# First expert layer of a two-layer transformer block: weighing and adding an expert's output on VectorE instead of ScalarE and GpSimd

## The chip, the cores and the metric

The kernel runs on one core of a Trainium2 chip. A core has TensorE (matmuls; PE in the profile, its weight loads PEld), VectorE (DVE), ScalarE (ACT), GpSimd (POOL) and SyncE (SP, which issues transfers). Each engine takes its own instructions strictly in order and meets the others only at semaphores, so an instruction that waits holds up everything behind it on its engine. The metric is the device time of one execution in microseconds (us).

## The reference

Four batches of 512 tokens of 128 numbers go through six blocks: expert layer 0, attention 0, expert layer 0 again, expert layer 1, attention 1, expert layer 1 again. Each block normalises its input and adds its output to `x`. The change lies in the two calls of expert layer 0, where all eight experts run on every token and the routing weights are applied to all eight, none is skipped:

```
w = _routing_weights(x, Wr, temperature)          # (b, t, 8)
gate = jnp.einsum('btd,edi->beti', x, Wg)
up = jnp.einsum('btd,edi->beti', x, Wu)
h = jax.nn.silu(gate) * up
e_out = jnp.einsum('beti,eid->betd', h, Wd)
out = jnp.einsum('bte,betd->btd', w, e_out)       # x = x + 0.5 * out
```

## The kernel before

The 2048 tokens are 16 tiles of 128, in four groups of four tiles (512 tokens). `x` stays in SBUF. One call of `ffn0` runs 32 steps: step s is group s // 8 and expert s % 8. The first call is the first block. The second call (`srt` is set) also prepares expert layer 1, which sorts tokens by their experts: the 16 steps of its shared part (`srt.tensor_gate_up`, `srt.tensor_down`) follow the 32 without a break, and between the steps run the sorting pieces of each group (`vector_group`).

In each step TensorE makes gate and up (three matmuls each, L404 to L406) for step s+1, then the four matmuls of `down(s)` (L1324) for step s. ScalarE makes the silu of gate (`sg`, L1204), VectorE the product with up (`hidden`, hT, L1237), which `down` reads. Before the change ScalarE then multiplies each of the four 128x128 results by its tokens' routing weight (`scale`, `ys`, L1196), and a 128x512 add brings `ys` into `x` (`add`, L1122): on GpSimd in all but the last step of the first call and for the first 12 steps of the second, on VectorE for the rest.

What stands around the steps is placed by hand: tables of step numbers (`statistics_at`, `normalise_at`, `routed_at`, ...) say at which step each engine's code takes a piece of the normalisation (bn_stats L197, L200, L202; the power -1/2 on GpSimd, L208; normalise, L215), of the routing (`FFN0.route`, L309 to L345), or of the sorting. The sorting of group g ends with `rows` on VectorE (L505 to L507, which writes `row_of`). On that GpSimd starts the group's 16 scattered writes to DRAM (`pool_dispatch`, L455), and between two of them it makes the power for the next group's normalisation. SyncE starts expert layer 1's tile loads (L713) when the last `down` is done and all 64 of these writes have landed.

Of the kernel before, what the change touches and what calls it, by code (L numbers as in the profile page):

```python
# [7 lines left out]
F32 = mybir.dt.float32  # L8
# [3 lines left out]
ALU = mybir.AluOpType  # L12
ACT = mybir.ActivationFunctionType
AX = mybir.AxisListType.X
P = 128
# [17 lines left out]
def build(nc, a, out):  # L33
    B, S, D = a["x"].shape
# [3 lines left out]
    GW = 4 * P  # L38
# [3 lines left out]
    with ExitStack() as ctx:  # L42
# [4 lines left out]
        def signal(name, step=1):  # L47
            return Signal(ctx.enter_context(nc.semaphore(name)), step)
# [207 lines left out]
        w_high_ready, w_low_ready = signal("w_high_ready"), signal("w_low_ready")  # L256
        scaled_done, wtab_ready, sorted_low_ready = signal("scaled_done"), signal("wtab_ready"), signal("sorted_low_ready")
        gate_done, up_done, down_done = signal("gate_done"), signal("up_done"), signal("down_done")
# [149 lines left out]
        class Sorted:  # L408
# [225 lines left out]
            def tensor_down(self, s, experts):  # L634
                g, e = divmod(s - self.first, SHARED)
                PE.wait_ge(*hidden_done(s + 1))
                if e == 0 and g > 1:
                    PE.wait_ge(*shared_added(g - 1))
                elif e == 0 and self.first:
                    PE.wait_ge(*scaled_done(self.first - 1 + g))  # L640
                for j in range(4):
                    last = PE.matmul(bank[4 + g % 2][:, j * P:(j + 1) * P], hT[s % 2][:, j * P:(j + 1) * P], experts[e].w[:, 2, :],  # L642
                                     start=e == j == 0, stop=e == j == SHARED - 1, skip_group_check=True)
                last.then_inc(*down_done.inc)
# [433 lines left out]
        def ffn0(updated, outer, norm, srt=None, following=None):  # L1078
# [5 lines left out]
            experts = kept + [Expert(f"{n}_{name}", inner) for n in range(4, 12 if srt else 8)]  # L1084
            ys = [sb(f"ys{p}_{name}", [P, GW], F32, inner) for p in range(2)]
            fresh = experts[0:8] if first else experts[4:12]
# [4 lines left out]
            summed = [added(rows * (g + 1)) for g in range(NG)]  # L1091

            POOL_ADDS = 12 if srt else STEPS - 1


# [17 lines left out]
            def following_at(s, piece):  # L1113
                return [g for g in range(NG - 1) if following and s == rows * (g + 1) + FOLLOWING[piece]]

            def add(engine, s):
                g = s // rows
                xg = x[:, 4 * g:4 * g + 4, :]
                engine.wait_ge(*scaled_done(s + 1))
                if s % rows:  # L1120
                    engine.wait_ge(*added(s))
                engine.tensor_tensor(xg, ys[s % 2][:, :].rearrange("p (j d) -> p j d", d=D), xg, ALU.add).then_inc(*added.inc)  # L1122

# [13 lines left out]
            def pool_engine():  # L1137
                def low(g):
                    cols = slice(g * GW, (g + 1) * GW)
                    POOL.wait_ge(*x_high_ready(g + 1))  # L1140
                    POOL.tensor_tensor(x_low[:, cols], xnT[:, cols], x_high[:, cols], ALU.subtract).then_inc(*x_low_ready.inc)

                norm.power(0)
                norm.power(1)
                low(0)
                if first:
                    low_part(fresh[0], 0)
                    low_part(fresh[1], 1)
                if first:
                    low_part(fresh[2], 2)  # L1150
                    low_part(fresh[3], 3)
                else:
                    norm.power(2)
                for s in range(POOL_ADDS):
                    for i in weights_at.get(s, ()):
                        low_part(fresh[i], i)
                    if s in power_at:
                        norm.power(power_at[s])
                    add(POOL, s)
                    if s in low_at:  # L1160
                        low(low_at[s])
                    if srt and s == rows - 1:
                        srt.norm.power(0)
                    for g in range(NG - 1):
                        if following and s == rows * (g + 1) + 1:
                            following.power(g)
                if srt:
                    POOL.wait_ge(*zeroed(NE))
                    for g, transfers in enumerate((6, 4, 3, 0)):
                        srt.pool_dispatch(g, transfers)  # L1170

            def scalar_engine():
# [13 lines left out]

                def scale(s):
                    g, e = divmod(s, rows)
                    if s in (0, rows, 2 * rows):
                        SCL.wait_ge(*wtab_ready(g + 1))  # L1190
                    SCL.wait_ge(*down_done(s + 1))
                    if s > 1:
                        SCL.wait_ge(*added(s - 1))
                    for j in range(4):
                        t = 4 * g + j
                        last = SCL.mul(ys[s % 2][:, j * P:(j + 1) * P], bank[4 + s % 2][:, j * P:(j + 1) * P], wtab[:, t, e:e + 1])  # L1196
                    last.then_inc(*scaled_done.inc)

                for s in range(steps):
# [17 lines left out]
                    for g in groups_at(s, "exp"):  # L1217
                        srt.scalar_exp(g)
                    if 0 < s <= STEPS:
                        scale(s - 1)  # L1220
                    if s in scalar_route_at:
                        FFN0.scalar_route(scalar_route_at[s])
                if not srt:
                    scale(STEPS - 1)

            def vector_engine():
                def split(g):
                    cols = slice(g * GW, (g + 1) * GW)
                    DVE.wait_ge(*norm.ready(g))
                    DVE.tensor_copy(x_high[:, cols], xnT[:, cols]).then_inc(*x_high_ready.inc)  # L1230

                def hidden(s):
# [30 lines left out]
                for s in range(steps):  # L1263
# [7 lines left out]
                    for n, piece in routed_at.get(s, ()):  # L1271
                        assert next(routes[n]) == piece
                    if s in statistics_at:
                        norm.statistics(statistics_at[s], updated[statistics_at[s]])
# [9 lines left out]
                    for piece in Sorted.TABLES:  # L1284
                        if NG - 1 in groups_at(s, piece):
                            next(tables)
                    if POOL_ADDS < s <= STEPS:
                        add(DVE, s - 1)
                    for g in groups_at(s, "variance"):
# [5 lines left out]
                if srt:  # L1295
                    srt.vector_shared_add(NG - 1)
                else:
                    add(DVE, STEPS - 1)

            def tensor_engine():  # L1300
# [16 lines left out]
                def down(s):  # L1317
# [3 lines left out]
                    if s > 1:  # L1321
                        PE.wait_ge(*scaled_done(s - 1))
                    for j in range(4):
# [47 lines left out]
            wtab_ready.ends(3)  # L1371
            scaled_done.ends(STEPS)
            added.ends(STEPS)
# [11 lines left out]
        def attn0(updated, scope, norm):  # L1385
# [446 lines left out]
            def tensor_engine():  # L1832
                PE.wait_ge(*smalls)
                for b in range(B):
# [3 lines left out]
                    if b == 1:  # L1838
                        PE.wait_ge(*scaled_done(0))
                    if b == 2:  # L1840
# [630 lines left out]
```

## Time and profile before

| | us |
|---|---|
| median of 3 runs | 877.46 |
| lowest and highest run | 875.3, 881.89 |
| the profiled execution | 880.06 |
| its span, from first to last instruction | 878.6 |

Some 1.5 us of the profiled execution lie outside its span. A prediction is an amount of change in the span, set against the median. The first call of `ffn0` takes about 12 to 104 us of the span, the second about 312 to 473 with the shared part.

### The profile page before, as it was taken

What the parts mean: (1) busy time and instruction counts of PE and PEld (TensorE: products, weight loads), DVE (VectorE), ACT (ScalarE), POOL (GpSimd) and SP (SyncE); (2) the same over time, 40 slices, a digit from 0 to 9 for tenths busy, and PEclk for the clock granted to TensorE, in tenths of its full rate; (3) what the DMA queues carried; (4) which work ended last, traced back from release to release, by engine and by line L of the source; (5) the groups of instructions that cost most, each with busy time, mean ns of one, the idle gap of its engine ahead of it and who ended that gap; (6) DMA issues with size and microseconds to landing.
All of it is one profiled execution on the core that took longest, in us unless ns stands there. A gap on an engine that the chain in (4) does not pass through costs nothing.

```text
span 878.6 us, 19350 instructions
## 1 busy us (share of the span) xinstructions
PE 724.0 (82%) x6670; PEld 556.0 (63%) x6670; DVE 530.4 (60%) x1596; ACT 401.5 (46%) x971; POOL 446.0 (51%) x489
## 2 busy tenths in 40 slices
PE   7889998889999898888998677875888987788830
PEld 6778856569977567777776455553666774555520
DVE  6975596558856287867782354443876662354524
ACT  3657654556425455455413355640554323455520
POOL 4755530435500046375673367775357771477770
PEclk9999998999978998899999999997998998899985
DMA  9999999480045091011111444425001112344417
GB/s 229 214 216 217 217 214 219 97 160 4 5 101 111 1 324 37 1 46 37 44 56 52 107 105 109 107 79 209 1 31 54 56 57 50 86 109 111 111 52 245
DMA packets 121024, 93.98 MB, mean 107 GB/s; under 512 B 14176, under 2 KB 111840, under 8 KB 120544
## 3 DMA queue, kind: packets, MB, share of 16 engines
q1 hardware_dynamic: 104256, 70.00, 36.1%
q0 software_dynamic: 9216, 19.68, 6.5%
q10 hardware_dynamic: 7456, 3.07, 1.7%
q8 instruction: 54, 0.88, 0.4%
q14 instruction: 42, 0.34, 0.1%
HBM read 31.76 MB, written 57.41 MB: 101 GB/s over the span
## 4 chain that ended last, share of the span: by engine, by line
PE 39%; POOL 16%; DVE 15%; issue 12%; SPq 9%; ACT 5%; DMA 4%; ACTq 1%; DVEq 0%; POOLq 0%
POOL sorted_rows L455 8%; SPq L713 7%; POOL expert_rows L731 7%; PE banks L1939 5%; PE banks L1324 4%; PE banks L404 2%; PE banks L405 2%; PE banks L406 2%; PE banks L916 2%; DVE hT L1237 2%; PE banks L642 1%; PE banks L176 1%; PE banks L1956 1%; PE banks L1900 1%; DVE rows_x L215 1%
## 5 line engine op out<-in xcount | busy, mean ns | idle before, releaser
L731 POOL DMA_INDIRECT expert_rows<-y,goal x160 | 153.2, 957 | 103.9 <-DVE y L854 55.7
L455 POOL DMA_INDIRECT sorted_rows<-rows_x,row_of x128 | 126.4, 987 | 67.2 <-issue 37.2
L1196 ACT ACTIVATE ys<-banks,wtab 128x128 f32<-128x128 f32 x256 | 73.1, 370 | 65.2 <-PE banks L1324 53.5
L916 PE MATMUL banks<-routed_w,t 128*64 x320 | 83.0, 403 | 11.0 <-issue 5.5
L404 PE MATMUL banks<-x_high,w_high 128*128 128x512 f32 x192 | 86.1, 449 | 0.4 <-POOL w_low L1075 0.4
L1324 PE MATMUL banks<-w,hT 128*128 128x128 f32 x512 | 75.2, 293 | 11.1 <-DVE hT L1237 10.9
L916 PE MATMUL banks<-routed_scratch,t 128*64 128x256 f32 x320 | 83.1, 403 | 0.0
L1122 POOL TENSOR_TENSOR x<-ys,x 128x512 f32<-128x512 f32 x43 | 55.5, 1290 | 54.3 <-ACT ys L1196 54.0
L1324 PEld LDWEIGHTS banks<-w,hT 128*128 128x128 f32 x512 | 69.0, 203 | 20.2 <-DVE hT L1237 17.7
L406 PE MATMUL banks<-x_high,w_low 128*128 128x512 f32 x192 | 77.6, 404 | 0.0
L405 PE MATMUL banks<-x_low,w_high 128*128 128x512 f32 x192 | 77.1, 402 | 0.0
L763 ACT COPY routed_scratch<-routed_w 128x384 f32 x160 | 69.8, 509 | 11.2 <-issue 9.0
L208 POOL TENSOR_TENSOR rstd<-rstd,mhalf 128x4 f32<-128x4 f32 x24 | 25.6, 1065 | 96.3 <-DVE rstd L202 96.1
L916 PEld LDWEIGHTS banks<-routed_w,t 128*64 128x64 f32 x320 | 42.5, 143 | 37.2 <-issue 22.3
L1237 DVE TENSOR_TENSOR hT<-sg,banks 128x512 f32<-128x512 f32 x64 | 43.8, 684 | 30.0 <-ACT sg L1204 27.7
L823 DVE COPY t<-banks 128x512 f32<-128x512 f32 x38 | 26.2, 689 | 58.2 <-PE banks L894 54.4
L776 ACT COPY hT<-banks 128x512 f32<-128x512 f32 x38 | 22.2, 585 | 76.4 <-PE banks L923 59.6
L842 DVE TENSOR_TENSOR h<-sg,banks 128x512 f32<-128x512 f32 (+1 forms) x42 | 27.7, 659 | 36.9 <-ACT sg L770 22.1
L1939 PE MATMUL banks<-routed_w 64*64 64x72 f32 x1536 | 48.9, 223 | 0.6 <-DVE routed_w L1755 0.6
L1939 PEld LDWEIGHTS banks<-routed_w 64*64 64x64 f32 x1536 | 48.3, 133 | 1.2 <-DVE routed_w L1755 1.0
L176 PE MATMUL banks<-wqkv,ident 128*128 128x384 f32 x96 | 37.8, 542 | 11.9 <-DMA xnT<-expert_rows 8.9
L930 PE MATMUL banks<-routed_w,hT 128*64 x320 | 44.7, 283 | 1.8 <-ACT hT L776 1.8
(342 smaller groups left out, 1720.4 us busy)
## 6 DMA issues: line engine op xcount, KB each, us to landing
sorted_rows<-zeros SPq DMA_DIRECT2D x32, 1120.0 KB, 17.3
tile<-sorted_rows SPq DMA_DIRECT2D x252, 35.0 KB, 2.0
routed_w<-in_ffn_w SPq DMA_DIRECT2D x8, 768.0 KB, 11.4
w<-in_ffn_w SPq DMA_DIRECT2D x20, 192.0 KB, 5.6
expert_rows<-y,goal POOLq DMA_INDIRECT x160
tile<-sorted_rows ACTq DMA_DIRECT2D x68, 35.0 KB
qS<-x_high SPq DMA_DIRECT2D x8, 256.0 KB, 6.5
sorted_rows<-rows_x,row_of POOLq DMA_INDIRECT x128
```

What stands on the lines that cost most here:

```text
L404: PE.matmul(ps, expert.high[:, n, :], x_high[:, cols], start=True, stop=False)
L405: PE.matmul(ps, expert.high[:, n, :], x_low[:, cols], start=False, stop=False)
L406: return PE.matmul(ps, expert.low[:, n, :], x_high[:, cols], start=False, stop=True)
L455: POOL.indirect_dma_start(sorted_rows, bass.IndirectOffsetOnAxis(self.row_of[:, g, i:i + 1], 0), rows_x[:, 4 * g + i // TOPK, :], None).th ...
L713: SP.dma_start(tile[q % 3][ROWS * h:ROWS * h + ROWS, i, :], sorted_rows[bass.ds(row, ROWS), :]).then_inc(*(head_loaded if q == 0 and i > 1 ...
L731: POOL.indirect_dma_start(expert_rows, bass.IndirectOffsetOnAxis(goal[:, 4 * q + i:4 * q + i + 1], 0), y[q % 6][:, i * P:(i + 1) * P], Non ...
L763: last = SCL.copy(odd[q % 3][:, i, :], routed.w[:, bass.ds(expert[4 * q + i], 1), :].rearrange("p o c -> p (o c)"))
L916: last = PE.matmul(pairs(q)[ROWS * h:ROWS * h + ROWS, i, :], t[q % 2][:, rows], weights(q, i, h, slice(0, 2 * P)), start=True, stop=True)
L1196: last = SCL.mul(ys[s % 2][:, j * P:(j + 1) * P], bank[4 + s % 2][:, j * P:(j + 1) * P], wtab[:, t, e:e + 1])
L1237: DVE.tensor_tensor(hT[s % 2][:, :], sg[s % 2][:, :], bank[2 + s % 2][:, :], ALU.mult).then_inc(*hidden_done.inc)
L1324: last = PE.matmul(bank[4 + s % 2][:, j * P:(j + 1) * P], hT[s % 2][:, j * P:(j + 1) * P], experts[s % rows].w[:, 2, :], start=True, stop= ...
L1939: last = PE.matmul(bank[2 * b + k // 4][r, c + cols.start:c + cols.stop], X[r, k, 0:M], X[r, k, cols], start=True, stop=True)
```

## The change

The scaling on ScalarE, the buffers `ys`, the adds on GpSimd and the adds on VectorE are all gone. In their place VectorE runs four `scalar_tensor_tensor` per step, each of which reads a 128x128 result from PSUM, multiplies it by the routing weight of its tokens (one number per partition) and adds the tile of `x`. `scaled_done` is gone: who waited for it waits for `added`.

```
-            def add(engine, s):
-                ...
-                engine.wait_ge(*scaled_done(s + 1))
-                if s % rows:
-                    engine.wait_ge(*added(s))
-                engine.tensor_tensor(xg, ys[s % 2][:, :].rearrange("p (j d) -> p j d", d=D), xg, ALU.add).then_inc(*added.inc)
...
-                for s in range(POOL_ADDS):
+                for s in range(rows if srt else STEPS):
...
-                    add(POOL, s)
...
-                def scale(s):
-                    ...
-                    for j in range(4):
-                        t = 4 * g + j
-                        last = SCL.mul(ys[s % 2][:, j * P:(j + 1) * P], bank[4 + s % 2][:, j * P:(j + 1) * P], wtab[:, t, e:e + 1])
-                    last.then_inc(*scaled_done.inc)
...
+                def weigh_and_add(s):
+
+                    g, e = divmod(s, rows)
+                    if s in (0, rows, 2 * rows):
+                        DVE.wait_ge(*wtab_ready(g + 1))
+                    DVE.wait_ge(*down_done(s + 1))
+                    if e:
+                        DVE.wait_ge(*added(s))
+                    for j in range(4):
+                        t = 4 * g + j
+                        last = DVE.scalar_tensor_tensor(out=x[:, t, :], in0=bank[4 + s % 2][:, j * P:(j + 1) * P], scalar=wtab[:, t, e:e + 1],
+                                                        in1=x[:, t, :], op0=ALU.mult, op1=ALU.add)
+                    last.then_inc(*added.inc)
...
                     for n, piece in routed_at.get(s, ()):
                         assert next(routes[n]) == piece
+                    if 0 < s <= STEPS:
+                        weigh_and_add(s - 1)
                     if s in statistics_at:
                         norm.statistics(statistics_at[s], updated[statistics_at[s]])
...
-                    if POOL_ADDS < s <= STEPS:
-                        add(DVE, s - 1)
...
                     if s > 1:
-                        PE.wait_ge(*scaled_done(s - 1))
+                        PE.wait_ge(*added(s - 1))
```

The weighing of step s-1 comes in step s right behind the product `hidden(s)` and the routing pieces, and ahead of the pieces of normalisation and sorting. Two places on VectorE show it.

VectorE in step 12 of the first call, before: the product (hT0), the pieces "powers" and "cubes" of the routing, the normalisation for the attention behind (rows_x), the next product.

```order
L1237 TENSOR_TENSOR hT0<-sg0,banks 128x512
L313 TENSOR_SCALAR r_home<-r_home 128x8x8
L314 RECIPROCAL r_home<-r_home 128x8x8
L315 TENSOR_SCALAR r_home<-r_home 128x8x8
L316 SCALAR_TENSOR_TENSOR r_home<-r_home 128x8x8
L318 SCALAR_TENSOR_TENSOR r_home<-r_home 128x8x8
L319 TENSOR_TENSOR r_home<-r_home 128x8x8
L320 TENSOR_TENSOR r_home<-r_home 128x8x8
L321 TENSOR_TENSOR r_home<-r_home 128x8x8
L215 TENSOR_SCALAR rows_x<-x,mv,rstd 128x128 x4
L1237 TENSOR_TENSOR hT1<-sg1,banks 128x512
```

The same place after the change.

```order
L1222 TENSOR_TENSOR hT0<-sg0,banks 128x512
L313 TENSOR_SCALAR r_home<-r_home 128x8x8
L314 RECIPROCAL r_home<-r_home 128x8x8
L315 TENSOR_SCALAR r_home<-r_home 128x8x8
L316 SCALAR_TENSOR_TENSOR r_home<-r_home 128x8x8
L318 SCALAR_TENSOR_TENSOR r_home<-r_home 128x8x8
L319 TENSOR_TENSOR r_home<-r_home 128x8x8
L320 TENSOR_TENSOR r_home<-r_home 128x8x8
L321 TENSOR_TENSOR r_home<-r_home 128x8x8
L1213 SCALAR_TENSOR_TENSOR x<-banks,wtab,x 128x128 x4
L215 TENSOR_SCALAR rows_x<-x,mv,rstd 128x128 x4
L1222 TENSOR_TENSOR hT1<-sg1,banks 128x512
```

Four instructions have come in between the routing and the normalisation, ahead of the next product.

VectorE in step 31 of the second call, before: the product, then the sorting pieces "weights" and "rows" of the third group, whose last instruction writes row_of, then the add of step 30.

```order
L1237 TENSOR_TENSOR hT1<-sg1,banks 128x512
L495 TENSOR_SCALAR whole_0<-power_0 128x16
L496 RECIPROCAL whole_0<-whole_0 128x16
L497 SCALAR_TENSOR_TENSOR power_0<-power_0,whole_0 128x16
L498 TENSOR_REDUCE red_a<-power_0 128x4
L499 TENSOR_SCALAR red_a<-red_a 128x4
L500 RECIPROCAL red_a<-red_a 128x4
L501 TENSOR_TENSOR rows_x<-power_0,red_a 128x4x4
L505 TENSOR_TENSOR r_home<-r_home,banks 128x512
L506 TENSOR_REDUCE place_0<-r_home 128x16
L507 SCALAR_TENSOR_TENSOR row_of_0<-topi,place_0 128x16
L1122 TENSOR_TENSOR x<-ys0_1,x 128x512
```

The same place after the change.

```order
L1222 TENSOR_TENSOR hT1<-sg1,banks 128x512
L1213 SCALAR_TENSOR_TENSOR x<-banks,wtab,x 128x128 x4
L495 TENSOR_SCALAR whole_0<-power_0 128x16
L496 RECIPROCAL whole_0<-whole_0 128x16
L497 SCALAR_TENSOR_TENSOR power_0<-power_0,whole_0 128x16
L498 TENSOR_REDUCE red_a<-power_0 128x4
L499 TENSOR_SCALAR red_a<-red_a 128x4
L500 RECIPROCAL red_a<-red_a 128x4
L501 TENSOR_TENSOR rows_x<-power_0,red_a 128x4x4
L505 TENSOR_TENSOR r_home<-r_home,banks 128x512
L506 TENSOR_REDUCE place_0<-r_home 128x16
L507 SCALAR_TENSOR_TENSOR row_of_0<-topi,place_0 128x16
```

What stood behind row_of, one add of 128x512, stands ahead of it now, as four weighing instructions.

## Rows read from the trace of the kernel before

**Rows 1.** Timeline, one late step of the first call: start, us, engine, line, operation.

```profile
70.94 1.05 PE L1324 MATMUL banks<-w,hT 128*128 128x128 f32 x8
...
72.23 0.67 DVE L1237 TENSOR_TENSOR hT<-sg,banks 128x512 f32<-128x512 f32 x1
...
73.21 1.05 PE L1324 MATMUL banks<-w,hT 128*128 128x128 f32 x8
```

**Rows 2.** Busy time by stretch: length, PE, PEld, DVE, ACT, POOL, granted clock.

```profile
15.64:69.13 53.49, 46.07 (x267) 39.07 (x266) 43.57 (x165) 30.50 (x94) 29.51 (x26) 0.94 1.19 216
78.00:101.90 23.90, 23.90 (x152) 21.18 (x151) 10.02 (x23) 17.65 (x53) 13.95 (x12) 1.00 1.15 216
318.05:373.42 55.37, 46.95 (x262) 39.90 (x261) 46.42 (x181) 29.54 (x91) 26.56 (x25) 0.88 0.26 92
```

**Rows 3.** VectorE's waits in 15.64 to 69.13: us in total, times, longest.

```profile
DVE hT L1237 <- ACT sg L1204: 5.9, 5, 1.7
DVE r_home L309 <- PE banks L282: 2.1, 1, 2.1
```

**Rows 4.** VectorE's waits in 318.05 to 373.42.

```profile
DVE hT L1237 <- ACT sg L1204: 5.4, 5, 1.8
DVE hT L1237 <- PE banks L406: 1.6, 1, 1.6
```

**Rows 5.** Timeline, VectorE: instructions nearest to the new one, back to back.

```profile
44.41 0.86 DVE L197 BATCH_NORM_STATS2 stats<-x 128x6 f32<-128x128 f32 x4
...
460.47 0.29 DVE L582 SCALAR_TENSOR_TENSOR spare_at<-banks,row,spare 128x80 f32<-128x80 f32 x1
460.68 0.68 DVE L612 TENSOR_TENSOR hT<-sg,banks 128x512 f32<-128x512 f32 x1
```

**Rows 6.** Timeline, VectorE and GpSimd: stretched instructions of the first call.

```profile
24.11 0.31 DVE L202 TENSOR_SCALAR rstd<-mv 128x4 f32<-128x4 f32 x1
...
63.42 1.18 DVE L337 TENSOR_TENSOR r_home<-r_home 128x64 f32<-128x64 f32 x1
64.64 0.22 DVE L338 TENSOR_TENSOR r_home<-r_home,red_b 128x64 f32<-128x64 f32 x1
...
66.71 1.06 DVE L345 TENSOR_TENSOR wtab<-r_home,red_a 128x64 f32<-128x64 f32 x1
...
63.15 1.36 POOL L1122 TENSOR_TENSOR x<-ys,x 128x512 f32<-128x512 f32 x1 [5.56 <-ACT ys L1196]
```

**Rows 7.** Line 1237, the product: ns shortest, median, longest of 64.

```profile
L1237 DVE TENSOR_TENSOR hT<-sg,banks x64: 673/686/690, 15.6 to 425.6; 128x512 f32<-128x512 f32 x64
```

**Rows 8.** Timeline, second call: stretched instructions, first and last before row_of.

```profile
325.41 2.94 DVE L215 TENSOR_SCALAR rows_x<-x,mv,rstd 128x128 f32<-128x128 f32 x4
...
359.27 0.41 DVE L332 CAST topf<-topi 128x16 f32<-128x16 uint32 x1
```

**Rows 9.** Timeline, second call: row_of, GpSimd's scattered writes, the power, the tile loads.

```profile
383.65 1.28 DVE L215 TENSOR_SCALAR rows_x<-x,mv,rstd 128x128 f32<-128x128 f32 x4 [3.58 <-POOL rstd L208]
...
402.50 0.17 DVE L507 SCALAR_TENSOR_TENSOR row_of<-topi,place 128x16 uint32<-128x16 uint32 x1
...
429.48 1.16 POOL L455 DMA_INDIRECT sorted_rows<-rows_x,row_of  x1 [4.67 <-DVE row_of L507]
...
469.93 0.96 POOL L455 DMA_INDIRECT sorted_rows<-rows_x,row_of  x1 [0.30 <-issue]
...
473.41 20.96 SPq L713 DMA_DIRECT2D tile<-sorted_rows  x30
```

**Rows 10.** Chain of waits, the last `down` of the second call's shared part.

```profile
471.21 2.01 PE banks L642 x16
```

**Rows 11.** VectorE's waits from 373.42 to 429.2.

```profile
DVE x L1122 <- ACT ys L1196: 7.7, 5, 2.1
DVE rows_x L215 <- POOL rstd L208: 5.9, 2, 3.6
```

**Rows 12.** Timeline, TensorE: the first long wait for a product.

```profile
35.15 1.16 PE L1324 MATMUL banks<-w,hT 128*128 128x128 f32 x8 [2.48 <-DVE hT L1237]
```

More of the change, by code:

```diff
@@ L256, in build @@
         w_high_ready, w_low_ready = signal("w_high_ready"), signal("w_low_ready")
-        scaled_done, wtab_ready, sorted_low_ready = signal("scaled_done"), signal("wtab_ready"), signal("sorted_low_ready")
+        wtab_ready, sorted_low_ready = signal("wtab_ready"), signal("sorted_low_ready")
         gate_done, up_done, down_done = signal("gate_done"), signal("up_done"), signal("down_done")
@@ L639, in tensor_down @@
                 elif e == 0 and self.first:
-                    PE.wait_ge(*scaled_done(self.first - 1 + g))
+                    PE.wait_ge(*added(self.first - 1 + g))
                 for j in range(4):
@@ L1084, in ffn0 @@
             experts = kept + [Expert(f"{n}_{name}", inner) for n in range(4, 12 if srt else 8)]
-            ys = [sb(f"ys{p}_{name}", [P, GW], F32, inner) for p in range(2)]
             fresh = experts[0:8] if first else experts[4:12]
@@ L1091, in ffn0 @@
             summed = [added(rows * (g + 1)) for g in range(NG)]
-            POOL_ADDS = 12 if srt else STEPS - 1
             statistics_at = {2: 2, 4: 3} if first else {1: 3}
@@ L1114, in following_at @@
                 return [g for g in range(NG - 1) if following and s == rows * (g + 1) + FOLLOWING[piece]]
-            def add(engine, s):
-                g = s // rows
-                xg = x[:, 4 * g:4 * g + 4, :]
-                engine.wait_ge(*scaled_done(s + 1))
-                if s % rows:
-                    engine.wait_ge(*added(s))
-                engine.tensor_tensor(xg, ys[s % 2][:, :].rearrange("p (j d) -> p j d", d=D), xg, ALU.add).then_inc(*added.inc)
             def sync_engine():
@@ L1185, in scalar_engine @@
                     high_part(fresh[3], 3)
-                def scale(s):
[L1188 to L1193, printed above, removed]
-                    for j in range(4):
-                        t = 4 * g + j
-                        last = SCL.mul(ys[s % 2][:, j * P:(j + 1) * P], bank[4 + s % 2][:, j * P:(j + 1) * P], wtab[:, t, e:e + 1])
-                    last.then_inc(*scaled_done.inc)
                 for s in range(steps):
@@ L1218, in scalar_engine @@
                         srt.scalar_exp(g)
-                    if 0 < s <= STEPS:
-                        scale(s - 1)
                     if s in scalar_route_at:
                         FFN0.scalar_route(scalar_route_at[s])
-                if not srt:
-                    scale(STEPS - 1)
             def vector_engine():
@@ L1297, in vector_engine @@
                 else:
-                    add(DVE, STEPS - 1)
+                    weigh_and_add(STEPS - 1)
             def tensor_engine():
@@ L1371, in ffn0 @@
             wtab_ready.ends(3)
-            scaled_done.ends(STEPS)
             added.ends(STEPS)
@@ L1838, in tensor_engine @@
                     if b == 1:
-                        PE.wait_ge(*scaled_done(0))
+                        PE.wait_ge(*added(0))
                     if b == 2:
```

## The prediction, made before the changed kernel ran

> **What bounds the kernel now.** I read the busy time by stretch first, because an average over the whole span hides that the two calls have quiet and crowded parts. In the quiet part of the first call TensorE is busy in all of the 23.90 us at the full granted clock, and VectorE in 10.02 of them [rows 2]. A step takes 2.27 us there, from one `down` to the next (70.94 to 73.21), and ScalarE and GpSimd only have to keep up. Their work leaves the chain, but nothing ends earlier for it. This is where the change moves most work and where it is worth nothing.
>
> The crowded parts are the routing at the start of each call and the sorting in the second. Between the first product at 15.64 us and the eighteenth at 69.13, TensorE is busy for 46.07 of 53.49 us and VectorE for 43.57. In the second call, up to the first row_of, it is 46.95 and 46.42 of 55.37 [rows 2]. TensorE idles there because a product comes late, as in the 2.48 us before 35.15 [rows 12]. So in these stretches I ask what VectorE has to issue, what it waits for, and what it loses.
>
> The end of the second call has a second path. GpSimd begins its writes for the third group at 429.48, right after row_of, and the last write of the fourth group starts at 469.93; it has no pause in between but for 0.30 us an instruction. The tile loads begin at 473.41 [rows 9], 0.19 us behind the last `down`, which ends at 471.21 + 2.01 = 473.22 [rows 10]. If a write takes until the loads' start to land, both paths end together, so whatever moves the third row_of moves the end.
>
> **The price of the new instruction.** Nothing in this trace is a 128x128 `scalar_tensor_tensor` with a weight per partition out of PSUM. The nearest row is exactly that operation on 80 columns: it starts at 460.47 and the next instruction at 460.68, so 0.21 us apart [rows 5]. The product behind it has 432 columns more and takes 0.68 where the 80 columns take 0.29, so a column costs about 0.9 ns; 48 more columns make it 0.255, say 0.26, and four make 1.04 us. (The same rows show that 0.08 us of an instruction overlap with the next, so a product or an add of 0.69 costs the queue 0.61.) The bounds: four bn_stats over 128 columns without a weight go by in 0.86 with the tail, about 0.78 from start to start [rows 5]; above, I allow 1.15. I take 1.04, from the nearest row.
>
> **What goes.** Beside the scaling and the adds themselves, stretches of VectorE go. At 63.42 an instruction of 64 columns takes 1.18 us, and it ends with the GpSimd add that started at 63.15 and took 1.36; the next one of its size, unhindered, takes 0.22. Fourteen are stretched so in the first crowded part, the first by 0.14 us at 24.11 and the last by 0.83 at 66.71 [rows 6]; together they lose 10.5 us. Two of them stood behind a GpSimd instruction that stays (the low parts of x), so 8.5 us are freed. In the second call thirteen lose 9.2 us, from 325.41 (2.94 instead of 1.11) to 359.27 (0.41 instead of 0.17) [rows 8]; 5.4 us of these stood behind adds. The new instruction reads one tensor from SBUF and one from PSUM, as the product does, and none of the 64 products was stretched: 673 to 690 ns [rows 7].
>
> [...]
>
> **First call, to the eighteenth product.** 53.5 us as they are, less VectorE's waits of 5.9 + 2.1 = 8.0 [rows 3], less 8.5 freed, plus 16 weighings of 1.04 = 16.6: 53.6. The waits for silu (5.9) should go, since ScalarE no longer has scaling in front of it. The wait for the router's matmuls (2.1) is TensorE's and stays in part. With every stretch gone and no wait left it is 51.6, so 1.9 less than now; with 2.1 of waits and a new stretch or so it is 3 more. I take the middle, 0.5 us later. TensorE feels it: at 72.23 + 0.67 the product ends only 0.31 us ahead of the `down` at 73.21 [rows 1]. From there each step has VectorE 0.61 + 1.04 = 1.65 us to issue against 2.27, which absorbs the later pieces. The last add at the call's end goes too, but TensorE follows on with other groups' work there, so I give nothing for it. First call: **+0.5 us**.
>
> **Second call, to the first row_of.** 55.4 less 5.4 + 1.6 = 7.0 of waits [rows 4], less 5.4 freed, less one add (0.6 from start to start) that stood on VectorE already, plus 14 weighings = 14.6: 57.0, so 1.6 later with no wait left. All 9.2 us of stretches freed would make it 2.2 earlier; 2.5 us of waits that stay make it 4.1 later. I take **+1.0**, the middle.
>
> **From row_of to row_of.** The groups are a chain: row_of, six (later four, three) writes and the power on GpSimd, the normalisation that VectorE waits for (3.58 us at 383.65), transposes, router, sorting, next row_of, 29.1 us after the first at 402.50 [rows 2, 9]. In its last steps VectorE has no slack. Before, two adds of 0.6 (1.2) lie between; after, three weighings (3.1) do, since the one of the step itself now goes ahead of row_of. That is **+1.9** for the second group. The third is the same with 0.6 back, because the add that stood between the normalisation and the product moves into a wait: **+1.3**. VectorE's waits of 7.7 us for scaling [rows 11] don't pay for it: they lie where TensorE hasn't yet done the `down`, and the weighing waits there too. Past the third row_of GpSimd's writes carry the delay to the end of the call.
>
> **The sum.** 0.5 + 1.0 + 1.9 + 1.3 = 4.7 us on the profiled span, nothing for the quiet parts, whose cover is TensorE itself. Set against the median of 877.46, since that execution was 2.6 us above it: **882.2 us**. Its own range adds the ends: from -1.9 - 2.2 + 1.9 + 0.7 = -1.5 (876) to 3 + 4.1 + 1.9 + 1.9 = 10.9 (888).
>
> **Rivals.** (1) TensorE becomes the bound again and the kernel is faster. With 0.78 per weighing and every stretch gone, the first part is 53.6 - 16 x 0.26 - 2.0 = 47.4, with 1 us of waits 5 us earlier; the second 57.0 - 14 x 0.26 - 3.8 + 2.5 = 52.1, so 3.3 earlier; the chain still adds 1.1 + 0.5. That is 6.7 less, 870.8 (1.1 being three weighings of 0.78 against two adds, and 0.5 the same with 0.6 back). For it: 10.5 and 9.2 us of stretches are real. Against it: the row with the very operation says 0.21 for 80 columns.
>
> (2) Slower, by the clock. TensorE's granted clock is 1.00 in the quiet part, but 0.94 and 0.88 in the crowded ones [rows 2]: between its two levels, 2.4 and 1.2 GHz, 0.88 means that a quarter of 55.37 us, 13.3, ran at the lower one, after idle times such as the 2.48 us before 35.15. If waits for weighing double that time in the second call, 13.3 us more at half speed cost 6.6 on top of 4.7: 888.8. It decides from the point where waits as long as that one come in steps that have none now; the sums above spread the added work over all steps, so I expect more short waits than long ones.
>
> (3) The chain takes up nothing. If the 7.7 + 5.9 us in which VectorE waits between the first and third row_of [rows 11] do hold the weighings, 1.9 + 1.3 vanish and 1.5 us are left: 879. For it: the waits are four times the added work. Against: their places.
>
> **How the numbers follow.** Forecast 0.55, (1) 0.14, (2) 0.13, (3) 0.18. The range for 8 in 10 reaches from part of (1) to (2): 873 to 889. About 1%, 8.8 us, is what a measurement of this kernel can tell from no change, as three runs alone spread by 6.6. Faster than 868.7 needs more than all of (1): 0.04. Slower than 886.2 is (2) and the top of the forecast: 0.18. Within: 0.78.
>
> **What the changed profile would show.** Four weighings in 1.1 us; stretched VectorE instructions only beside the low parts, the powers and the weights' low parts; the product at 69.13 within 2 us of now; ScalarE no longer named before a product. In the second call row_of 1 us later in the first group, 3 in the second, 4 in the third, and the last write and the tile loads later by as much. I am wrong if row_of comes earlier in every group, if weighings take under 0.9 us or are stretched, or if the tile loads move without row_of.

## The result, and the profile after

The changed kernel takes 886.61 us (median of four runs, 885.29 to 895.27), the kernel before 876.38 (median of four). The ratio of the two times is 1.0129, with a 95% interval of 1.0073 to 1.0185: slower by 1.3%, and by 10.2 us from median to median. The forecast was 882.2, in a range of 873 to 889. The sign and the range hold; the forecast's 4.7 us are less than half of the 10.2.

The profiled execution took 887.53 us, with a span of 886.3 (before 878.6). In some of the profiled executions, of the change and of parts of it, the attention between the calls takes 221 to 227 us instead of 213 to 218, or the first product starts 1 to 2 us later, so I compare stages from one start to another. Medians are over all runs, while the ratios leave out slow runs, those more than 1.5% above their kernel's fastest.

The busy time by stretch comes first, with the columns of [rows 2]: first product to eighteenth, a quiet part, and the second call's first product to its first row_of.

```profile
17.30:72.86 55.56, 46.39 (x271) 36.92 (x271) 51.72 (x228) 14.42 (x30) 9.65 (x10) 0.98 1.18 210
77.55:100.85 23.30, 23.30 (x148) 20.67 (x146) 20.74 (x68) 6.57 (x11) 1.01 (x1) 1.00 1.16 216
320.92:380.94 60.02, 48.61 (x266) 40.34 (x264) 54.89 (x236) 15.54 (x35) 11.47 (x13) 0.89 0.25 89
```

VectorE is now busy for 51.72 of 55.56 us and 54.89 of 60.02, TensorE for 46.39 and 48.61: VectorE is the busiest engine of both crowded parts. In the quiet part its busy time doubles, from 10.02 us in 23.90 to 20.74 in 23.30, and nothing gets slower.

The weighing itself, as a group (ns shortest, median, longest), and one late step of the first call in VectorE's timeline:

```profile
L1213 DVE SCALAR_TENSOR_TENSOR x<-banks,wtab,x x256: 338/343/353, 22.9 to 439.0; 128x128 f32<-128x128 f32 x128
```

```profile
71.23 0.68 DVE L1222 TENSOR_TENSOR hT<-sg,banks 128x512 f32<-128x512 f32 x1
71.83 1.12 DVE L1213 SCALAR_TENSOR_TENSOR x<-banks,wtab,x 128x128 f32<-128x128 f32 x4
72.86 0.68 DVE L1222 TENSOR_TENSOR hT<-sg,banks 128x512 f32<-128x512 f32 x1
```

Four weighings start at 71.83 and the next product at 72.86, 1.03 us on, and the longest of 256 is 353 ns. So the price taken from [rows 5] is right, and none is stretched, as none of the products in [rows 7] was. Few of the weighings could have been: 15 of the 256 ran beside a GpSimd TENSOR_TENSOR, 4 of them beside a low part, and none of these took more than 345 ns. In [rows 1] the product ended 0.31 us ahead of its `down`; here `down` waits for it, at 71.96, though only for 0.18 us.

Of the stretches in [rows 6] and [rows 8] those beside low parts are left, some 2 us in the first stretch and some 4 in the third, counted against the usual time of each shape. VectorE's longest and, in the same time, GpSimd's two instructions, timeline:

```profile
330.41 2.37 DVE L215 TENSOR_SCALAR rows_x<-x,mv,rstd 128x128 f32<-128x128 f32 x4
```

```profile
329.54 1.41 POOL L1075 TENSOR_TENSOR w_low<-w,w_high 128x256 fp32r<-128x256 f32 x2
330.91 1.28 POOL L1129 TENSOR_TENSOR x_low<-xnT,x_high 128x512 fp32r<-128x512 f32 x1
```

VectorE's waits (us in total, times, longest), in the first stretch and then in the third, against [rows 3] and [rows 4]:

```profile
DVE r_home L309 <- PE banks L282: 1.8, 1, 1.8
```

```profile
DVE x L1213 <- PE banks L1309: 2.3, 1, 2.3
DVE hT L1222 <- ACT sg L1179: 0.9, 2, 0.4
```

The waits for silu are gone but for 0.9 us. The wait for the router's matmuls stays at 1.8 (2.1 before), and there is a new one: a weighing waits 2.3 us for `down`. The place is just ahead of the first row_of. VectorE's timeline there:

```profile
370.46 0.69 DVE L1222 TENSOR_TENSOR hT<-sg,banks 128x512 f32<-128x512 f32 x1
371.07 1.12 DVE L1213 SCALAR_TENSOR_TENSOR x<-banks,wtab,x 128x128 f32<-128x128 f32 x4
...
373.28 0.29 DVE L483 TENSOR_TENSOR r_home<-r_home 128x128 f32<-128x128 f32 x1
...
374.02 0.69 DVE L1222 TENSOR_TENSOR hT<-sg,banks 128x512 f32<-128x512 f32 x1
377.05 1.13 DVE L1213 SCALAR_TENSOR_TENSOR x<-banks,wtab,x 128x128 f32<-128x128 f32 x4 [2.35 <-PE banks L1309]
...
380.94 0.18 DVE L507 SCALAR_TENSOR_TENSOR row_of<-topi,place 128x16 uint32<-128x16 uint32 x1
```

And TensorE's in the same time, ahead of row_of and (last line) one step later:

```profile
373.62 0.49 PE L534 MATMUL banks<-r_home,before 128*128 128x128 f32 x2 [3.01 <-DVE r_home L483]
373.95 1.20 PE L540 MATMUL banks<-r_home,ones 128*128 128x96 f32 x6
374.96 2.05 PE L1309 MATMUL banks<-w,hT 128*128 128x128 f32 x8
...
378.53 1.06 PE L1309 MATMUL banks<-w,hT 128*128 128x128 f32 x8
```

The same rank matmul in the trace of before:

```profile
368.97 0.49 PE L534 MATMUL banks<-r_home,before 128*128 128x128 f32 x2 [0.23 <-DVE r_home L483]
```

It is a circle. The weighing at 371.07 stands ahead of the count (the sorting piece that marks which experts each token goes to), whose mask (L483) comes at 373.28. TensorE's rank matmul (L534), which finds each token's place among those of its experts, waits 3.01 us for the mask, where the same wait was 0.23 us before, and `down` is queued behind the rank. Then `down` runs at a low clock, 2.05 us for what takes 1.06 one step later. The next weighing waits 2.35 us for that `down`, with row_of behind it. The weighing at 371.07 is 1.04 of the added 2.8 us of TensorE's wait; what makes the rest is not shown.

GpSimd's first write of the third group and last of the fourth, then the tile loads, answer to [rows 9]:

```profile
437.97 0.96 POOL L455 DMA_INDIRECT sorted_rows<-rows_x,row_of  x1 [5.40 <-DVE row_of L507]
...
478.22 0.96 POOL L455 DMA_INDIRECT sorted_rows<-rows_x,row_of  x1 [0.30 <-issue]
```

```profile
481.72 1.33 SPq L713 DMA_DIRECT2D tile<-sorted_rows  x2
```

The three are 8.5 us (third group), 8.3 and 8.3 us later. The chain of waits still has the last `down` right ahead of the loads, as in [rows 10]:

```profile
479.52 2.01 PE banks L642 x16
```

Stage by stage, the profiled pair adds up like this; every entry is a difference of two starts in VectorE's timeline (the products, then row_of), and the last runs to the end of the span:

| stage | before | after | more | forecast |
|---|---|---|---|---|
| start to first product | 15.64 | 17.30 | +1.66 | 0 |
| first to 18th product | 53.49 | 55.56 | +2.07 | +0.5 |
| 18th to 32nd | 32.81 | 32.37 | -0.44 | 0 |
| attention, to the second call's first product | 216.11 | 215.69 | -0.42 | 0 |
| to the first row_of | 55.37 | 60.02 | +4.65 | +1.0 |
| to the second row_of | 29.08 | 29.70 | +0.62 | +1.9 |
| to the third row_of | 26.53 | 26.88 | +0.35 | +1.3 |
| to the tile loads, and the rest | 449.6 | 448.8 | -0.8 | 0 |

That is the 7.7 us between the spans. The first entry is chance: ScalarE waits 2.27 us there for the DMA of the first weights, four later executions with the same first call have their first product at 15.67 to 15.84, and one with the old first call has it at 16.72.

### The profile page after: what moved, and what is told of

It is laid out like the page before. It is cut to its first block, busy times and chain, and to the rows that moved or that the text cites. A ratio compares the mean times of both kernels' runs of the same rounds, so it can differ in the third digit from the quotient of the medians.

```text
span 886.3 us, 19223 instructions
## 1 busy us (share of the span) xinstructions
PE 724.9 (82%) x6670; PEld 551.2 (62%) x6670; DVE 568.7 (64%) x1831; ACT 335.5 (38%) x715; POOL 389.7 (44%) x446
## 4 chain that ended last, share of the span: by engine, by line
PE 38%; DVE 20%; POOL 13%; issue 11%; DMA 6%; ACT 5%; SPq 3%; ACTq 3%; DVEq 0%; POOLq 0%
POOL sorted_rows L455 8%; PE banks L1923 5%; POOL expert_rows L731 4%; PE banks L916 4%; DVE x L1213 4%; PE banks L1309 4%; SPq L713 3%; DMA tile<-sorted_rows 2%; ACTq L791 2%; PE banks L404 2%; PE banks L405 2%; PE banks L406 2%; DVE hT L1222 2%; DVE rows_x L215 2%; PE banks L642 1%
## 5 line engine op out<-in xcount | busy, mean ns | idle before, releaser
L1309 PEld LDWEIGHTS banks<-w,hT 128*128 128x128 f32 x512 | 66.2, 198 | 30.6 <-DVE hT L1222 28.6
L1179 ACT ACTIVATE sg<-banks 128x512 f32<-128x512 f32 x64 | 38.1, 597 | 110.9 <-PE banks L406 110.8
L1213 DVE SCALAR_TENSOR_TENSOR x<-banks,wtab,x 128x128 f32<-128x128 f32 x256 | 71.9, 344 | 9.6 <-PE banks L1309 8.1
L776 ACT COPY hT<-banks 128x512 f32<-128x512 f32 x38 | 22.2, 585 | 75.2 <-PE banks L923 59.5
L176 PE MATMUL banks<-wqkv,ident 128*128 128x384 f32 x96 | 40.9, 578 | 9.0 <-DMA xnT<-expert_rows 6.1
L894 PE MATMUL banks<-ident,tile 128*128 128x128 f32 x160 | 28.3, 300 | 22.9 <-DMA tile<-sorted_rows 22.6
```

Of the source, the lines that this page charges most:

```text
L176: PE.matmul(b[:, 0:3 * D], ident[:, :], wqkv[:, :], start=True, stop=True)
L1213: last = DVE.scalar_tensor_tensor(out=x[:, t, :], in0=bank[4 + s % 2][:, j * P:(j + 1) * P], scalar=wtab[:, t, e:e + 1], in1=x[:, t, :], o ...
L1309: last = PE.matmul(bank[4 + s % 2][:, j * P:(j + 1) * P], hT[s % 2][:, j * P:(j + 1) * P], experts[s % rows].w[:, 2, :], start=True, stop= ...
```

## The experiments

Theory A: the loss lies in the place of the weighing in VectorE's queue, ahead of pieces for which TensorE waits in order. Theory B: it is the plain amount of VectorE's work, in whatever order. The kernel before ran beside each group of experiments, and took 875.61, 876.88 and 877.98 us.

**The weighing behind the step's other work, everywhere.**

```
                     for n, piece in routed_at.get(s, ()):
                         assert next(routes[n]) == piece
-                    if 0 < s <= STEPS:
-                        weigh_and_add(s - 1)
...
+                    if 0 < s <= STEPS:
+                        weigh_and_add(s - 1)
                     for g in groups_at(s, "variance"):
```

> The same weighings, but each is issued behind the rest of VectorE's work of its step, where the add of the kernel before stood. Theory A, the place in the queue: in the second call the weighing ahead of the sorting's count makes TensorE wait 3.01 us for the mask (L483), the following down runs at the low clock, and the next weighing then waits 2.35 us for it with row_of behind it. Then the first row_of comes 56 to 57 us after the first product instead of 60.0, the second and third another 0.5 to 1 us earlier each, and the time is 881 to 883 us. Theory B, the plain sum of VectorE's work: the number of weighings is the same, so row_of stays at 59 to 60.5 us and the time at 885 to 887.

Measured: 884.1 us, ratio 1.0068 (1.0025 to 1.0111). VectorE, timeline, the second call's first product and its first row_of:

```profile
325.34 0.69 DVE L1222 TENSOR_TENSOR hT<-sg,banks 128x512 f32<-128x512 f32 x1 [0.89 <-PE banks L406]
...
380.24 0.17 DVE L507 SCALAR_TENSOR_TENSOR row_of<-topi,place 128x16 uint32<-128x16 uint32 x1
```

The first row_of comes 54.90 us after the first product, the next after 28.36 and 25.49, so the third after 108.75 (116.60 with the change, 110.98 before): all of the second call's loss is gone, and 1.1 of the first call's 2.07 us (54.47 to the eighteenth product). The stages are A's. The time is not, by 1 to 3 us. By its stages this execution reaches the third row_of 1.7 us sooner than the one of before; its span is 8.0 us longer all the same, by 1.8 at the start (first product at 17.47), 4.9 in the attention (221.0 us) and 2.9 behind the third row_of. The longer time is clear of the noise, as the interval shows; where it lies in the other runs, from 874.9 to 887.88, one trace can't tell. So the stages that I read are won back, and most of the time is not.

**One call at a time.** In the one kernel `direct` is `first`, in the other `not first`:

```
+            direct = first
+            POOL_ADDS = (rows if srt else STEPS) if direct else 12 if srt else STEPS - 1
...
-                    if 0 < s <= STEPS:
+                    if 0 < s <= STEPS and not direct:
                         scale(s - 1)
...
+                    if 0 < s <= STEPS and direct:
+                        weigh_and_add(s - 1)
```

> Only the first call weighs on VectorE; the second is as before the change. By the traces the first call gave up 2.1 us to the eighteenth product and 1.6 to the last. If the first product's delay of 1.66 us (17.30 instead of 15.64) was one execution's late weights, the first product is back near 15.6 and the time is 877.5 to 879; if it comes with the change, it is at 17.3 again and the time is 879.5 to 881.

> Only the second call weighs on VectorE. By the traces it holds most of the loss: first row_of 4.65 us later after the first product, then 0.6 and 0.4 more, 0.8 given back later, so 881 to 882.5. If the two calls are independent, what this and the kernel with the first call alone add to the time of before makes up the whole difference of 10.2 us; the rival, that they meet in something shared (the start, the clock), leaves 3 us or more of it.

Measured: 882.56 us, ratio 1.0068 (1.0029 to 1.0106), for the first call alone, and 887.4 us, 1.0115 (1.0062 to 1.0169), for the second alone. Both are above what I expected. The calls don't add up: their ratios make 1.8% where the whole change makes 1.3%, though the intervals allow either. The stages are clearer. With the first call changed, its first product is back at 15.81, it takes 56.69 us to the eighteenth product, and the second call, as before, takes 53.91 to the first row_of. With the second changed, it is 53.43 and 60.23, in the longest of its four executions (898.49). So by the stages each call's loss is its own. The old second call took 55.37 us to the first row_of in one execution and 53.91 in the other, so the 60.02 of the change are 4.65 or 6.1 us more. The time with the first call changed is 3 to 4 us above what its stages explain (+3.2 and -0.5); its profiled execution lost 4.5 us in the attention, where the granted clock was 0.68 from 150 to 170 us (1.00 in the profile after). But the profiled execution with the first call untouched lost 10.8 us there, so nothing shows that the change brings it on, and nothing excludes that it makes such executions more frequent.

**ScalarE scales, VectorE adds every step, GpSimd none** (before.py's lines):

```
-            POOL_ADDS = 12 if srt else STEPS - 1
+            POOL_ADDS = 0
...
-                    add(POOL, s)
```

> ScalarE scales as before the change, VectorE adds in every step behind its other work, GpSimd adds nothing. It keeps what frees VectorE from GpSimd (8.5 and 5.4 us of stretches) and pays 0.61 us a step instead of 1.04. If VectorE's queue is the price, with half of its waits for ScalarE left, the eighteenth product comes 51 us after the first and the first row_of 54.5 after its first product, and the time is 871 to 874, faster than before. The rival, that VectorE's add waits for ScalarE's scaling behind silu and casts and holds the next product, gives 877 to 882.

Measured: 872.6 us, ratio 0.9927 (0.9887 to 0.9966). Busy time by stretch, columns as above:

```profile
15.71:66.06 50.35, 44.05 (x266) 36.14 (x267) 43.90 (x180) 30.43 (x93) 11.46 (x10) 1.00 1.17 218
66.06:100.06 34.00, 33.29 (x207) 28.92 (x206) 22.58 (x55) 24.02 (x72) 2.02 (x2) 1.00 1.10 214
316.67:367.59 50.92, 43.94 (x266) 37.13 (x265) 47.73 (x194) 29.45 (x91) 12.27 (x13) 0.97 0.28 98
```

The first crowded part is 3.1 us shorter than before and the second 4.5 (3.0 against the 53.91 of the other old second call), with TensorE's granted clock at 1.00 and 0.97 (0.94 and 0.88 before). The rival's waits for scaling are there, but small: 1.2 us in the first part, none in the second. So in these stages the dear part of the kernel before was GpSimd's add, which stretched VectorE; ScalarE's scaling, by the waits for it, cost little. The change removed both, and paid 1.04 us a step for work of which VectorE needs to do only 0.61.

**Only two of the second call's steps behind.**

```
+                    behind = bool(srt) and s in (rows + 5, rows + 6)
-                    if 0 < s <= STEPS:
+                    if 0 < s <= STEPS and not behind:
                         weigh_and_add(s - 1)
...
+                    if behind:
+                        weigh_and_add(s - 1)
```

> As the changed kernel, but in two of the second call's steps, 13 and 14 (the first group's count and its row_of), the weighing is issued behind the sorting pieces. If these two places make the loss, the first row_of comes 55.5 to 57 us after the first product (60.0 and 60.2 with the weighing ahead, 54.9 with it behind everywhere, 55.4 before), TensorE's wait for L483 shrinks from 3.0 to about 1.9 and the 2.3 us wait of a weighing for down is gone, while the second and third intervals stay as after the change (29.7 to 31.3 and 26.9 to 27.6): 881 to 883.5 us. The rival, that the early weighings of all crowded steps share the loss, gives 58 to 59.5 to the first row_of and 884.5 to 886.

Measured: 882.48 us, ratio 1.0086 (1.0052 to 1.012); the first row_of after 56.33 us, the next two after 29.69 and 26.87. The first product and the first row_of:

```profile
319.42 0.69 DVE L1222 TENSOR_TENSOR hT<-sg,banks 128x512 f32<-128x512 f32 x1 [0.45 <-ACT sg L1179]
...
375.75 0.17 DVE L507 SCALAR_TENSOR_TENSOR row_of<-topi,place 128x16 uint32<-128x16 uint32 x1
```

Two places out of 14 take 3.7 us off the 60.02, and the two later intervals are those of the change. One weighing, 1.04 us, now falls behind row_of. TensorE, timeline:

```profile
370.87 0.49 PE L534 MATMUL banks<-r_home,before 128*128 128x128 f32 x2 [1.97 <-DVE r_home L483]
...
371.79 1.31 PE L1312 MATMUL banks<-w,hT 128*128 128x128 f32 x8
```

The wait for L483 falls to 1.97 us and `down` from 2.05 to 1.31.

**The rank matmuls behind down.** VectorE's order is the change's:

```
-                    for g in groups_at(s, "rank"):
-                        srt.tensor_rank(g)
...
                     down(s)
+                    for g in groups_at(s, "rank"):
+                        srt.tensor_rank(g)
```

> As the changed kernel, but TensorE issues the rank matmuls of a group behind that step's down instead of ahead of it. If the loss is the circle (weighing ahead of the count, TensorE waits for the mask with down queued behind, the next weighing waits for that down), the waits of 3.0 and 2.3 us go and only the 1.04 us of the two weighings ahead of row_of stay: first row_of 57 to 58 us after the first product, 882 to 884.5. If the loss is VectorE's work alone, whose order is unchanged, it stays at 59.5 to 60.5 and the time at 885 to 887.

Measured: 882.94 us, ratio 1.0046 (1.0011 to 1.0081); the first row_of after 57.51 us, the next two after 30.16 and 25.75. TensorE and then VectorE, timeline, the latter with the first product and the first row_of:

```profile
370.06 1.16 PE L1309 MATMUL banks<-w,hT 128*128 128x128 f32 x8
372.48 0.49 PE L534 MATMUL banks<-r_home,before 128*128 128x128 f32 x2 [1.26 <-DVE r_home L483]
```

```profile
319.84 0.69 DVE L1222 TENSOR_TENSOR hT<-sg,banks 128x512 f32<-128x512 f32 x1 [0.44 <-ACT sg L1179]
...
372.87 0.69 DVE L1222 TENSOR_TENSOR hT<-sg,banks 128x512 f32<-128x512 f32 x1
373.48 1.12 DVE L1213 SCALAR_TENSOR_TENSOR x<-banks,wtab,x 128x128 f32<-128x128 f32 x4
...
377.35 0.17 DVE L507 SCALAR_TENSOR_TENSOR row_of<-topi,place 128x16 uint32<-128x16 uint32 x1
```

`down` is done before the mask comes, the weighing follows the product without a wait, and 2.5 us are back with not one VectorE instruction moved. This is the circle's own price (1.7 to 2.7 us against the 59.20 to 60.23 of the three executions with the change there); B, which gave 59.5 to 60.5, falls for this part of the loss.

**A fifth instruction in every weighing**, into a spare tile that nothing reads. At the first step of a group, where the weighing had no such wait, it also waits for the weighing before it on the same engine:

```
+                    elif s:
+                        DVE.wait_ge(*added(s))
+                    DVE.scalar_tensor_tensor(out=fifth[:, :], in0=bank[4 + s % 2][:, 0:P], scalar=wtab[:, 4 * g, e:e + 1],
+                                             in1=x[:, 4 * g, :], op0=ALU.mult, op1=ALU.add)
                     for j in range(4):
```

> The changed kernel with a fifth instruction in every weighing, of the same kind and size, whose result goes to a spare tile. If VectorE's queue has no slack in the crowded parts, each costs its whole 0.26 us there: first product to eighteenth 55.4 to 55.9 us becomes 59.5 to 60.1 (16 of them), first product to first row_of 59.2 to 60.2 becomes 62.8 to 63.9 (14), the two later intervals grow by 0.8 each, and the quiet part stays at 32.4: 893 to 898 us. The rival, that what is left of VectorE's waits (1.8 and 3.2 us) takes up the work, gives half of it or less: 57.5, 61.5 and 887 to 891.

Measured: 896.58 us, ratio 1.024 (1.0179 to 1.0301). VectorE, timeline, the first call's first product and its eighteenth:

```profile
16.39 0.69 DVE L1227 TENSOR_TENSOR hT<-sg,banks 128x512 f32<-128x512 f32 x1
...
75.68 0.68 DVE L1227 TENSOR_TENSOR hT<-sg,banks 128x512 f32<-128x512 f32 x1
```

The eighteenth product comes after 59.29 us (55.40 to 55.85 in four executions with the plain weighing at these places, 56.69 in the one with the first call alone changed), the first row_of after 62.56 (60.02 in the profile after, 59.20 and 60.23 in the two others), the next after 32.20 and 27.88, and the quiet part takes 32.71. So 16 added instructions of 0.26 us, 4.2 in all, cost 3.4 to 3.9 us in the first call, or 2.6 against the 56.69: VectorE has little or no slack there. Before row_of, 14 of them (3.6) cost 2.5 against the 60.02, between the two expectations, and 2.3 to 3.4 against the others. For the first call B is right.

**The change once more.**

> The changed kernel once more, for its spread. The first product 17.3 us after the start is taken for one execution's late weights: here 15.6 to 17.5. The stages to row_of should repeat within about 1 us (first call 55.6 to the eighteenth product, second 60.0 to the first row_of), and the median 884 to 888.

Measured: 889.5 us, ratio 1.0106 (1.0025 to 1.0187). First product at 15.67; 55.40 to the eighteenth, 59.20 to the first row_of. The circle is there again, with the 3.01 us wait of the rank matmul and 1.8 us of a weighing's wait for `down`. The stages repeat but for the second row_of, which comes 31.25 us after the first (29.70). The median is above what I expected, and the profiled execution, the longest of the five at 900.07, spent 226.9 us in the attention, where the same kernel had spent 215.7.

**Versions that might be faster.** VectorE weighs out of PSUM from step 18 of the first call and 16 of the second, and adds what ScalarE scaled in the steps ahead:

```
+            POOL_ADDS, DIRECT = 0, 18 if first else 16
...
-                        add(DVE, s - 1)
+                        add(DVE, s - 1) if s <= DIRECT else weigh_and_add(s - 1)
```

> ScalarE scales and VectorE adds in the crowded steps (up to 17 of the first call, 15 of the second), and VectorE weighs out of PSUM behind its other work from step 18 and 16 on; GpSimd adds nothing. The kernel with ScalarE's scaling and VectorE's adds everywhere had 872.6; its quiet part took 34.0 us where weighing takes 32.4, and its two later intervals 54.8 where weighing behind takes 53.9. So 870 to 871.5, if what is won in a stage reaches the end. The rival, that it is lost again in the attention between the calls and behind the writes, gives 872 to 874.

Measured: 881.94 us, ratio 1.002 (0.9976 to 1.0065), a miss: the ratio shows no change. The quiet part gains 0.9 us (33.11), but the way to the third row_of is 1.4 longer (51.47, 30.18, 25.50 against 50.92, 29.63, 25.21). With the median 10 us above the expectation and single runs from 870.74 to 887.59, what it lost beyond that stays open. In the other version, GpSimd keeps its adds of the first call's quiet part:

```
+            by_pool = range(18, STEPS - 1) if first else ()
...
+                    if s in by_pool:
+                        add(POOL, s)
```

> ScalarE scales everywhere; VectorE adds in the crowded steps and GpSimd adds in steps 18 to 30 of the first call, as it did before the change. The quiet part goes from the 34.0 us of VectorE's adds to the 32.8 of before, the rest stays (50.3 to the eighteenth product, 50.9 to 51.5 to the first row_of): 870.5 to 872.5, and 1 us less than VectorE's adds alone, which is less than the measurement tells, so it is read from the stage. The rival, that GpSimd's adds hold VectorE's instructions again, leaves the stage at 33.5 or above.

> ScalarE's scaling with VectorE's adds everywhere once more, in more rounds: 870 to 875 us and 0.99 to 0.997 of before, if the first result was no accident of its executions; the stages 50.3, 34.0 and 50.9 us again within 1 us. If the time of before is met instead (0.997 to 1.003), what the stages win is lost to executions with a low clock in the attention between the calls.

Measured: 873.34 us, ratio 0.9934 (0.9894 to 0.9973), and for VectorE's adds everywhere once more 876.81, ratio 0.9971 (0.9936 to 1.0005). The quiet part with GpSimd's adds took 33.28 us, the one without 34.02: 0.7 of the 1.2 us that I expected. The crowded parts came out at 51.16 and 51.42 with GpSimd's adds (the first 0.9 above the expectation) and at 50.60 and 50.97 without. VectorE's adds everywhere are 0.7 and 0.3% faster than before in the two results, the second with no change inside its interval; with GpSimd in the quiet part it is 0.7%, and the two can't be told apart. Both are faster than the change by more than 1%, by their ratios to the kernel before.

## Why the prediction was right in sign and short in size

**What held.** A weighing costs 1.04 us of the queue and isn't stretched. The quiet part gives nothing away (32.81 to 32.37 us). The stretches go: with the forecast's own terms and the waits that the trace of after shows, the first part is 53.5 - 8.0 + 1.8 - 8.5 + 16.6 = 55.4, measured 55.56, and the second 55.4 - 7.0 + 3.2 - 5.4 - 0.6 + 14.6 = 60.2, measured 60.02. The Trainium skill states in "SBUF — State Buffer", section "Who interferes with whom", that a VectorE instruction with at most one SBUF input, outside the modes that use two ports, doesn't contend with GpSimd. The trace agrees as far as it goes: 345 ns is the longest of the 15 weighings that ran beside a GpSimd TENSOR_TENSOR. The exception matters: the normalisation at 330.41 (L215), a TENSOR_SCALAR with one SBUF tensor and two numbers per partition, was stretched to 2.37 us, as were others with one SBUF tensor in [rows 6] and [rows 8] (L202, L332), so reading one SBUF tensor alone did not keep an instruction from being stretched; no run shows in which mode these ran. The last write and the tile loads move with row_of (8.3 us for its 8.5).

**What failed: the waits.** The step is "I take the middle" in both stages. The low end of each range needed every wait and every stretch gone. In the first call the wait for the router's matmuls stayed, 1.8 of 2.1 us, which I had named as TensorE's own; that is the +2.07 for +0.5. In the second I took +1.0, which is below the +1.6 that I had worked out with no wait left; 3.2 us stayed or came new, and that makes +4.65. The ends of my ranges, 3 and 4.1, were the better values; the second was still too low.

**What was missing.** I looked at how long the weighing takes and who waits for `down`, not at what stands behind it in the queue. It is ahead of the count, for which TensorE waits with `down` behind, and the next weighing waits for that `down`. Moving TensorE's rank behind `down` gives 2.5 us back, moving two weighings 3.7, moving all of them the whole of the stage's loss (54.90). In the first call the loss is VectorE's work itself, as the fifth instruction shows.

**The chain from row_of to row_of** was over-sized against the profiled pair: +1.9 and +1.3 forecast, +0.62 and +0.35 measured. Two other executions with the weighing there, both the longest of their kernels, had 31.25 and 31.29 us to the second row_of (+2.2) and 26.87 and 27.59 to the third, so how much it was over-sized is not settled. Between the first and third row_of VectorE's waits still held some of the weighings (4.6 us for `down` in four waits), as rival 3 had it; that rival fails as a forecast, since most of the loss came ahead of the chain.

**Rival 2, the clock**, is half right. The granted clock of the whole second stage is 0.89 (0.88 before), so no double share of low clock came. But inside it, after the 3.01 us wait, the busy time by stretch has it at 0.57, and that is part of the circle:

```profile
373.62:377.05 3.43, 3.43 (x17) 3.43 (x18) 1.05 (x2) 0.00 (x0) 0.00 (x0) 0.57 0.00 0
```

**Rival 1**, faster, fails with the price, 1.04 us where it needed 0.78; the kernel with VectorE's adds shows that its reason, the stretches, was sound: at 0.61 us a step both crowded parts come out shorter than before.

What stays open: the medians differ by 10.2 us and the profiled spans by 7.7, of which 1.66 is the late start. The kernel with the old second call reached its third row_of in 108.80 us, 2.2 less than the profiled execution of before, so that one lost some there. 7.7 - 1.7 + 2.2 is 8.2, and some 2 us of the 10.2 are in no stage that I can name. The kernels with the weighing behind everywhere and with the first call alone changed point the same way: both are 0.7% slower than before, and their stages explain none or under half of it.

## What to carry to other kernels

When work is moved onto the engine that bounds a stage, take its full price there, and strike only those waits that the change itself removes; a wait for a third engine stays. Ask of every added instruction what stands behind it in its queue, and whether another engine waits for that in order with the added instruction's own input behind it: here the same work a few pieces later took 5 us off one stage, though no more than about 0.6% off the time. And split a removal into its parts: here what shortened the stages was taking the add off GpSimd, and the scaling could stay on ScalarE, which had time. In the time that is 0.3 to 0.7%, of which the smaller result is within the noise.

## What the runs showed of the hardware

The granted clock between the calls changes from execution to execution of kernels that do the same there: 0.68 in 150 to 170 us of one, 1.00 in that of another, and the attention took 213.3 to 226.9 us. The changed kernel alone had 215.7 and 226.9, with 1.00 and 0.67 in that window. The first weights' DMA let ScalarE wait from nothing to 2.27 us. Both together are as large as the effect that was to be measured. The busy time from 150 to 170 us, in the kernel with the first call alone changed and then in the profile after:

```profile
150.00:170.00 20.00, 18.62 (x185) 13.65 (x182) 11.76 (x22) 8.98 (x24) 5.28 (x6) 0.68 0.36 73
```

```profile
150.00:170.00 20.00, 17.20 (x228) 11.50 (x228) 13.94 (x26) 11.88 (x31) 6.31 (x6) 1.00 0.50 100
```

And a single wait of 3.0 us on TensorE was followed by 3.4 us at 0.57, in which a `down` took 2.05 us instead of 1.06.
